# Normalised-tile evictions all on ScalarE through four PSUM banks, and a third bank pair in the up-projection

### What is the reference?

```python
def ffn(x, W1, b1, W2, b2):
    Wq1 = quantize(W1)      # clip(round(W / (mean|W| + EPS)), -1, 1)
    Wq2 = quantize(W2)
    h = relu(einsum('bsd,fd->bsf', x, Wq1) + b1)
    return einsum('bsf,df->bsd', h, Wq2) + b2

def attn(x, w_q, w_k, w_v):
    q, k, v = x @ w_q, x @ w_k, x @ w_v
    a = softmax(where(causal, q @ k.T / sqrt(1024), -inf))
    return a @ v

x = x + 0.5 * ffn(layernorm(x), W1, b1, W2, b2)
x = x + attn(layernorm(x), w_q, w_k, w_v)
x = x + 0.5 * ffn(layernorm(x), W1, b1, W2, b2)
```

### Which lines change?

In `ln_tr` odd tiles use `pA[0]` and `pA[1]` in place of `pT[0]` and `pT[1]`, with the gates that belong to them, and both copies of each tile are on ScalarE (before, one was on VectorE). In the up-projection the chunks go round three bank pairs (`pA[0,1]`, `pA[2,3]`, `pT[0,1]`) in place of two; which engine evicts a chunk stays as it was.

```diff
@@ ln_tr
                 for cb in range(2):
-                    bank = pT[cb]
+                    if i % 2 == 0:
+                        bank = pT[cb]
+                        glist, gi = gates["pt"], cb
+                    else:
+                        bank = pA[cb]
+                        glist, gi = gates["pa"], cb
                     for cc in range(4):
                         ch = cb * 4 + cc
...
-                            wait=[xm_v, gates["pt"][cb]] if cc == 0 else None)
+                            wait=[xm_v, glist[gi]] if cc == 0 else None)
                     dst = dest_fn(i, t, cb)
-                    eng = "vector" if cb == 0 else "scalar"
-                    sem = "sV" if cb == 0 else "sS"
-                    w.op(eng, lambda e, dst=dst, bank=bank: (
-                        e.tensor_copy(dst, bank[:]) if hasattr(e, "tensor_copy")
-                        else e.copy(dst, bank[:])),
-                         inc=(sem, 1), wait=[w.g("sT")])
-                    gates["pt"][cb] = w.g(sem)
+                    w.op("scalar", lambda e, dst=dst, bank=bank: e.copy(dst, bank[:]),
+                         inc=("sS", 1), wait=[w.g("sT")])
+                    glist[gi] = w.g("sS")
@@ ffn_phase, up-projection
-                        par = fc % 2
-                        banks = (pA[0], pA[1]) if par == 0 else (pA[2], pA[3])
+                        par = fc % 3
+                        if par == 0:
+                            banks, glist, g0i = (pA[0], pA[1]), gates["pa"], 0
+                        elif par == 1:
+                            banks, glist, g0i = (pA[2], pA[3]), gates["pa"], 2
+                        else:
+                            banks, glist, g0i = (pT[0], pT[1]), gates["pt"], 0
...
                                     wait=[wv, xln_rdy[0], xln_rdy[1],
-                                          gates["pa"][2 * par], gates["pa"][2 * par + 1]]
+                                          glist[g0i], glist[g0i + 1]]
...
-                            use_v = (par == 0)
+                            use_v = (fc % 2 == 0)
...
-                        gates["pa"][2 * par] = w.g(sem)
-                        gates["pa"][2 * par + 1] = w.g(sem)
-                        gates["h"][par] = w.g(sem)
+                        glist[g0i] = w.g(sem)
+                        glist[g0i + 1] = w.g(sem)
+                        gates["h"][fc % 2] = w.g(sem)
```

### What did one profiled run look like?

The page is one execution under the profiler, slowest core; times in us unless marked ns, Lnnn a source line. Parts: engine busy times, 40 slices in busy tenths (PEclk is TensorE's granted clock), DMA queues, the critical chain, the costliest instruction groups (busy, mean ns, idle before and its releaser), DMA issues.

```text
span 3547.6 us, 41635 instructions; the slowest of 8 cores (3520.6 to 3547.6 us)
## 1 busy us (share of the span) xinstructions
PE 2709.1 (76%) x16308; PEld 1593.0 (45%) x16308; DVE 913.8 (26%) x1407; ACT 566.6 (16%) x997; POOL 13.0 (0%) x22
## 2 busy tenths in 40 slices
PE   0067197996976676998994998899696676899898
PEld 0023074474432232476473467467342222457467
DVE  2444313214223222222212222211512322221211
ACT  4123001201112112210201111110121211120110
POOL 0000000000000000000000000000000000000000
PEclk9988598997987787998997999899797788899899
DMA  5897610212100000212213131121210000120221
GB/s 174 258 290 242 223 48 34 85 72 48 24 1 0 0 1 33 87 72 84 83 72 119 60 131 48 48 96 35 38 25 0 0 1 11 62 93 33 113 96 72
DMA packets 72922, 267.10 MB, mean 75 GB/s; under 512 B 4898, under 2 KB 29731, under 8 KB 60452
## 3 DMA queue, kind: packets, MB, share of 16 engines
q1 hardware_dynamic: 64772, 235.08, 19.1%
q0 software_dynamic: 7968, 29.36, 3.4%
HBM read 243.45 MB, written 33.55 MB: 78 GB/s over the span
## 4 chain that ended last, share of the span: by engine, by line
PE 71%; DVE 11%; DMA 9%; ACT 5%; issue 4%; SPq 1%; DVEq 0%; ACTq 0%
PE pY L476 25%; PE pA L419 22%; PE pY L642 6%; PE pA L583 4%; PE pA L523 3%; PE pA L545 3%; PE pA L564 3%; DVE xm L352 2%; DVE ssum L317 2%; DMA stream<-w2t 2%; DMA stream<-w1t 2%; DMA stream<-x 2%; PE pT L360 2%; DVE amid L370 2%; PE pY L481 1%
## 5 line engine op out<-in xcount | busy, mean ns | idle before, releaser
L476 PE MATMUL pY<-aw,abig 128*128 128x256 bf16 x8192 | 949.9, 275 | 121.6 <-DMA aw<-w2q 80.9
L419 PE MATMUL pA<-amid,aw 128*128 128x512 bf16 x4096 | 908.7, 386 | 105.0 <-DMA aw<-w1q 64.0
L476 PEld LDWEIGHTS pY<-aw,abig 128*128 128x128 bf16 x8192 | 786.0, 98 | 248.3 <-issue 126.0
L419 PEld LDWEIGHTS pA<-amid,aw 128*128 128x128 bf16 x4096 | 405.6, 99 | 605.7 <-issue 137.9
L436 DVE TENSOR_SCALAR abig<-pA,b1r_sb 128x512 bf16<-128x512 f32 x256 | 192.2, 751 | 644.9 <-PE pA L419 640.3
L486 DVE SCALAR_TENSOR_TENSOR stream<-pY,stream 128x256 f32<-128x256 f32 x256 | 108.7, 425 | 866.4 <-PE pY L481 865.8
L360 PE MATMUL pT<-id_sb,xm 128*128 128x128 bf16 x768 | 95.6, 303 | 275.2 <-DVE xm L352 275.2
L441 ACT ACTIVATE abig<-pA,b1r_sb 128x512 bf16<-128x512 f32 x256 | 175.9, 687 | 688.4 <-PE pA L419 684.2
L642 PE MATMUL pY<-abig,aw 128*128 128x512 bf16 x544 | 197.5, 524 | 96.4 <-ACT aw L634 95.3
L320 ACT ACTIVATE sqs<-stream 128x1024 f32<-128x1024 f32 x96 | 101.4, 1057 | 740.9 <-DVE stream L486 482.4
L360 PEld LDWEIGHTS pT<-id_sb,xm 128*128 128x128 bf16 x768 | 73.1, 136 | 297.4 <-issue 297.2
(11 more groups left out here) (58 smaller groups left out, 941.8 us busy)
## 6 DMA issues: line engine op xcount, KB each, us to landing
aw<-w1q SPq DMA_DIRECT2D x56, 1024.0 KB, 4.8
aw<-w2q SPq DMA_DIRECT2D x28, 2048.0 KB, 8.4
stream<-x SPq DMA_DIRECT2D x4, 4096.0 KB, 17.2
stream<-w1t SPq DMA_DIRECT2D x32, 512.0 KB, 9.4
stream<-w2t SPq DMA_DIRECT2D x32, 512.0 KB, 7.3
out<-stream SPq DMA_DIRECT2D x4, 4096.0 KB, 13.9
amid<-w1t SPq DMA_DIRECT2D x16, 512.0 KB, 8.2
aw<-w1t SPq DMA_DIRECT2D x16, 512.0 KB, 8.2
```

Of the source, the lines that this page charges most:

```text
L419: w.op("tensor", lambda e, stat=stat, bk=bk, ci=ci, hf=hf: e.matmul(bk[:], stat, xlng[:, 0, ci, hf * 512:(hf + 1) * 512], start=(ci == 0), ...
L476: w.op("tensor", lambda e, stat=stat, bank=bank, buf=buf, fc=fc: e.matmul(bank[:, 0:256], stat, buf[:, fc, :], start=(fc == 0), stop=False ...
```

### How fast was the old version?

| | |
|---|---|
| time, median of 3 runs | 3548.05 us (3544.46 to 3549.28) |
| profiled execution, its own time | 3549.56 us |
| span of its slowest core | 3547.6 us (the eight: 3520.6 to 3547.6) |
| mean granted TensorE clock | 0.884 of full speed on that core |
| TensorE matmul busy | 2709.1 us (76%) |
| VectorE / ScalarE busy | 913.8 us (26%) / 566.6 us (16%) |
| chain that ended last, by engine | PE 71%, DVE 11%, DMA 9%, ACT 5%, issue 4% |
| TensorE waits for `xm` before transposes (L360) | 275.2 us, 96 times |
| TensorE waits for an eviction in the up-projection (L419 behind L436) | 33.5 us, once |

### What did the forecast say?

The prediction took a serial loop of 2.48 us a tile to bound the transposes. Savings of 7 x 8.5 + 2 x 17.5 = 95 us, plus up to 8 from the first pass, gave likeliest 3448 us, between 3432 and 3466.

### What happened to the run time?

The edit saved 2.9% of the run time.

The changed kernel takes 3448.61 us (median; the kernel before beside it 3548.22): ratio 0.9712, 95% interval 0.970 to 0.9724, so 2.8 to 3.0% faster. Executions in which one die or both ran at a lower granted clock are left out of every comparison in this document.

The account below looks back on a forecast made before the run.

Parts of the forecast that it names:

- Main cause: In the tile transposes, VectorE's scaling waits behind its copy; moving that copy cuts a tile from 2.48 to 1.24 us.
- All exposed because TensorE has nothing else then: In the transpose passes, the whole 95 us saved shortens the kernel, since TensorE has no other work there.
- The sum: Over the passes before the K projection: 7 x 8.5 + 2 x 17.5 = 95 us saved.
- each of seven eight-tile passes: Eight-tile transpose passes after the one in the weight preparation: 12.1 us instead of 20.6, 8.5 us less each.
- the two sixteen-tile passes: Two sixteen-tile transpose passes before the K projection: 17.5 us less each.
- the first pass: Eight-tile pass in the weight preparation: up to 8 us more, since ScalarE must finish it before summing the weights.
- The terms of one eight-tile pass: 1.75 us until the first copy, 16 x 0.62 for copies, 0.35 us to the matmul: 12.1 us.
- Two more banks let TensorE follow: In the transposes, two added banks let TensorE keep up as scalings run ahead; no separate size given.
- The third bank pair should give nothing: In the up-projection, no net gain: it waited for a VectorE eviction once, 33.5 us, in the weight preparation.
- later waits for weights: In the weight preparation, these take back any gain on the 33.5 us eviction wait.
- The way to a slower kernel, a lower clock in the up-projection: Eight up-projection passes, about 113 us each, 15% longer: some 136 us added, near 3580 us; chance of slower 0.02.
- less rest for TensorE: Reason given for a lower granted clock in the eight up-projection passes, making each 15% longer.

### Why was the prediction right, and where it was off?

- **Main cause: right.** The prediction said that each tile's scaling on VectorE stands behind VectorE's copy of the tile before, and that this copy waits for its own tile's transposes: a serial loop of 2.48 us a tile, which the change would cut to the 1.24 us that two copies take on ScalarE. That is what happened. The kernel fell from 3548.2 to 3448.6 us mainly because VectorE's copy no longer stood between one tile's scaling and the next; ScalarE's copies then stood 1.24 us apart for each tile (two of 587 ns and their gaps), and the ten passes, the stretches from a first transpose to the first matmul of the next stage, fell from 282.7 to 188.2 us in all. With both copies on ScalarE and nothing else changed, the passes took 201.0 us. Most of the gain can also be had by order: with the copies left on both engines and four banks, which by themselves gave nothing (285.9 us), and the next tile's scaling issued ahead of the copy, a tile took 1.58 us and the passes 209.0. So 74 of the 94 us won in the passes can be had by order, and some 21 more come from leaving VectorE nothing but its 0.81 us of scaling a tile.
- **"All exposed because TensorE has nothing else then": right.** Behind an eight-tile pass the first matmul came 0.35 us after the end of the last copy. Of the 107.8 us between the two profiled executions (99.6 between the medians of all runs) 94.5 lie in the passes, 4.0 in the seven up-projections behind the head (the clock, below), 2.1 in the one in the head (the start of the program, where the weights are quantized) and 6.1 in the two attention stages behind their transposes. The last is not traced to the change: with the up-projection put back on two bank pairs these stages took 0.8 us less than before and not 6.1.
- **The sum: right in total, with terms off both ways, so that the hit to within a microsecond is in part luck.** It gave 8.5 us for each of seven eight-tile passes. Five gave 8.5 to 8.7; two gave 2.6 and 3.6 (medians of the cores), 10.8 us short. There the time came back as a new wait: the first weight loads of the next up-projection were issued behind a 4 MB store, landed after 18.0 us, and had been hidden by the longer pass. With the store moved behind these loads they landed in 7.3 us, both passes took 10.7 us and the kernel 3438 to 3441 us, some 12 us less than the one with two up-projection pairs on the same chip. The step that was missing is the question what else the shortened stage had been hiding. In the other direction, the two sixteen-tile passes gave 18.4 us each where 17.5 was forecast without a working (its own terms, 8.5 us and eight more tiles at 2.48 - 1.24, give 18.4), the first pass 8.6 where "up to 8" was, and the up-projections the 4 us that the sum did not have; these make up for more than half of the 10.8 us. The terms of one eight-tile pass add up to 12.0 us, not to the 12.1 that it wrote; 11.95 was measured.
- **"Two more banks let TensorE follow": right, but a small part.** Banks alone, with one copy still on VectorE, did nothing (ratio 0.9988). With both copies on ScalarE and only two banks the kernel took 3468 to 3471 us, on the chip on which the four-bank one with two up-projection pairs took 3451 to 3453 (once 3481). Most of that lies in the passes (201.0 us against 188.7): with two banks ScalarE stops for 0.20 us at every tile while a bank is handed over.
- **"The third bank pair should give nothing": right, though by another wait.** Without it seven up-projections took 114.0 to 114.5 us, with it 113.9 to 114.5. In the head, the one long wait for a VectorE eviction became 3.3 us shorter. The prediction had later waits for weights take that back; what took it back was the sum over the second weight matrix, for which TensorE waited 3.0 us longer. The wait for weights that its rows show, 64.0 us, comes ahead of the eviction and not later.
- **The way to a slower kernel, a lower clock in the up-projection: it did not come, and the small effect had the other sign.** In the first 10 us of one up-projection the granted clock was 0.72 before and 0.82 after, then 1.00 in both, and five up-projections became 0.7 to 0.9 us shorter. The prediction's reason, less rest for TensorE, does not tell the cases apart: with the next scaling issued first and the copies on both engines, a pass took 12.4 us in place of 19.5, and the up-projections behind it were as long as before (114.5 to 115.3 us against 114.8 to 115.3).

The page "TensorEngine Tiling (Array Packing)" of the Trainium skill, section "PSUM Bottleneck", advises to use both ScalarE and VectorE to empty PSUM when several small tiles share the array and the copies become the limit. This kernel does not pack the array, and its runs differ: with both engines a tile cost 2.48 us in the old order and 1.58 in the better one, with ScalarE alone 1.24, because here VectorE also makes the tile. The page "DMA: Bandwidth & Descriptors" of the Trainium skill, section "Issuing engines are not separate DMA queues", says that transfers started by different engines end up on the same 16 DMA engines and interleave. The transfers read here do not show that: the store and the loads were both issued by SP, and they did not interleave; from 1589 to 1601 us only the store moved.

### What carries over to other kernels?

When one in-order engine both produces a tile and empties the bank of the same tile, look at the distance between two of its first instructions: if it is longer than their busy time together (2.48 us against 0.81 + 0.69), issue the next tile's work first or give the copy to an engine that has nothing else to do, and only then count banks. Before a stage is shortened, list the transfers that run under it and how long each takes to land; one that nearly fills the old stage (16.3 us of 19.3) becomes the next wait. Put the load that the next stage needs ahead of a store that nobody waits for: here the loads, issued by the same engine as the store, moved only behind it.

### What did the runs show of the hardware that was not expected?

In the changed kernel the granted clock rose earlier in the up-projection, and the passes ahead of it were shorter; that the one is the reason for the other is not shown. Windows of one core, kernel before: the pass, the first 10 us of the up-projection behind it, and the rest (columns: us, busy us and instructions of each engine, granted clock, DMA share, GB/s):

```profile
579.50:600.20 20.70, 8.10 (x64) 6.20 (x64) 12.18 (x17) 4.69 (x8) 0.00 (x0) 0.50 0.00 0
600.20:610.00 9.80, 9.73 (x33) 3.90 (x34) 1.50 (x2) 0.00 (x0) 0.00 (x0) 0.72 0.01 2
610.00:715.00 105.00, 103.64 (x481) 46.80 (x478) 22.53 (x30) 21.86 (x32) 0.00 (x0) 1.00 0.22 82
```

and the changed kernel:

```profile
568.30:580.40 12.10, 7.65 (x64) 5.88 (x65) 6.63 (x9) 9.38 (x16) 0.00 (x0) 0.61 0.00 0
580.40:590.00 9.60, 9.59 (x37) 4.06 (x38) 1.50 (x2) 0.70 (x2) 0.00 (x0) 0.82 0.01 2
590.00:694.00 104.00, 102.77 (x477) 46.37 (x474) 22.53 (x30) 21.01 (x31) 0.00 (x0) 1.00 0.22 82
```

Before, all of this pass ran at 0.50 (1.2 GHz); after, the clock was up (2.4 GHz) for a part of it (0.61 in the mean, 1.00 in its last 2.4 us), fell again (0.62 in the next 2.6 us), and the first 10 us of matmuls ran at 0.82 in place of 0.72. The passes of two other runs speak against a simple rule. On the same core, the pass and the first 10 us behind it with the next scaling issued first and the copies on both engines:

```profile
561.50:574.40 12.90, 7.94 (x65) 6.23 (x66) 11.46 (x16) 4.69 (x8) 0.00 (x0) 0.50 0.00 0
574.40:584.40 10.00, 10.00 (x36) 3.97 (x36) 1.50 (x2) 0.39 (x1) 0.00 (x0) 0.75 0.01 2
```

and with both copies on ScalarE through two banks:

```profile
571.10:584.20 13.10, 9.23 (x65) 5.69 (x66) 6.41 (x8) 9.39 (x16) 0.00 (x0) 0.50 0.00 0
584.20:594.20 10.00, 10.00 (x41) 4.22 (x42) 1.50 (x2) 1.38 (x2) 0.00 (x0) 0.86 0.01 2
```

Both passes are much shorter than before and stay at 0.50 throughout; behind the one the clock is near the old 0.72, behind the other it is above the 0.82 of the changed kernel. What decides when it rises was not tried and stays open.

Not expected either: two loads and a store issued by one engine within 2.3 us did not share the DMA engines. The store's 4 KB packets ran first, for twelve microseconds alone, and the loads' 8 KB packets behind them.
